# Another aim for the count of kept keys, and the flag of bad rows reduced by GpSimd

## The edit

The count at which the threshold aims grows by one. The marks of bad rows are reduced over the partitions by GpSimd, with the maximum, in place of the product with a column of ones on TensorE; TensorE's waits for the flag go, and VectorE reads the result from SBUF. GpSimd takes the new instruction after `turn_to_gaps(k + 1)` and ahead of `pick_near(k, 0)`.

```diff
-AIM = KEEP + 8.5
+AIM = KEEP + 9.5
...
+        bad_all = sb("bad_all", [P, R])
...
+                def share_bad(s):
+                    m = SE * g + plan.search0[s]
+                    pool.wait_ge(bad_ready, PRIMED + m + 1)
+                    pool.sem_inc(pool_turns)
+                    nc.gpsimd.partition_all_reduce(bad_all[:], bad[:], P, RMAX).then_inc(flag_ready, 1)
...
                     if k + 1 < NB:
                         turn_to_gaps(k + 1)
+                    if 0 <= k - 1 < NB and plan.search[k - 1]:
+                        share_bad(k - 1)
                     if k < NB and plan.search[k]:
...
                 def turn_inverse(s):
                     pe.wait_ge(inverse_ready, PRIMED + NB * g + s + 1)
                     pe.wait_ge(share_ready, PRIMED + NB * g + s)
-                    if s and plan.search[s]:
-                        pe.wait_ge(flag_read, PRIMED + SE * g + plan.search0[s] + 1)
...
-                    pe.wait_ge(flag_read, PRIMED + SE * g + (plan.search0[t] if t >= 1 else 0))
...
-                def raise_flag(s):
-                    n = SE * g + plan.search0[s]
-                    pe.wait_ge(f_read, PRIMED + T * g + s + 1)
-                    pe.wait_ge(bad_ready, PRIMED + n + 1)
-                    pe.matmul(ps_x[0:1, 0:R], ones[:], bad[:], start=True, stop=True).then_inc(flag_ready, 1)
...
-                    if 0 <= k - 1 < NB and plan.search[k - 1]:
-                        if k >= 2:
-                            pe.wait_ge(share_ready, PRIMED + NB * g + k - 1)
-                        raise_flag(k - 1)
...
-                    V.tensor_copy(flag[:, 0:R], ps_x[0:1, 0:R]).then_inc(flag_read, 1)
+                    V.tensor_copy(flag[:, 0:R], bad_all[0:1, 0:R]).then_inc(flag_read, 1)
```

More of the change, by code:

```diff
@@ L715, in attention_program @@
         floor_sb = sb("floor_sb", [P, 2])
-        ones = sb("at_ones", [P, 1])
         part_max = sb("part_max", [P, R, 2])
@@ L746, in attention_program @@
         consts_in = sem("at_consts_in")
-        ones_ready = sem("at_ones_ready")
         qk_in = sem("qk_in")
@@ L854, in _ @@
         def _(pool):
-            nc.gpsimd.memset(ones[:], 1.0).then_inc(ones_ready, 1)
             with pool.Fori(0, G) as g:
@@ L897, in _ @@
             pe.wait_ge(consts_in, PRIMED + 16 * 7)
-            pe.wait_ge(ones_ready, PRIMED + 1)
             with pe.Fori(0, G) as g:
```

## The program it belongs to

```python
draft = jnp.einsum('bhqd,bhkd->bhqk', qr, kr)
draft = draft + jnp.where(causal_future, neg, 0)
num_remain = max(min(Sq, MIN_REMAIN), Sq - int(Sq * MASK_OUT))
_, draft_indices = jax.lax.top_k(draft, num_remain)
...
scores = jnp.einsum('bhqd,bhkd->bhqk', qr, kr) / np.sqrt(HD) + mask
attn = jax.nn.softmax(scores, axis=-1)
out = jnp.einsum('bhqk,bhkd->bhqd', attn, v)
```

## Baseline

| what | value |
| --- | --- |
| device time, median of 3 | 5817.07 us (5805.12 to 5820.57) |
| the profiled execution | 5824.95 us |
| its span in the profile | 5823.2 us |
| TensorE matmul busy | 3902.4 us (67%) |
| VectorE busy | 3880.8 us (67%) |
| ScalarE busy | 3159.7 us (54%) |
| GpSimd busy | 1684.9 us (29%) |
| VectorE's scans of bisections, line 1249 | 124 of them |
| VectorE's reads of the flag, line 1226 | 120 of them |

### One profiled run, no edit

One profiled execution on the slowest core, in us unless ns is written; L12 is line 12 of the kernel. 1 busy time (PEld: TensorE's weight loads), 2 busy tenths in 40 slices (PEclk: granted clock), 3 DMA queues, 4 the chain that ended last, 5 costly groups with the idle time before them and its releaser, 6 DMA issues. The chain is left out here.

```text
span 5823.2 us, 88724 instructions
## 1 busy us (share of the span) xinstructions
PE 3902.4 (67%) x22724; PEld 2210.2 (38%) x22724; DVE 3880.8 (67%) x16089; ACT 3159.7 (54%) x5196; POOL 1684.9 (29%) x1119
## 2 busy tenths in 40 slices
PE   6488887776537754775547667767764477577679
PEld 5344443334324432343224433433442234334434
DVE  2222223888678867886778768868886788688831
ACT  1011112787448744885448657856873487478710
POOL 0000001453224322442224234424431244244300
PEclk8788887667556765676656756765675567666789
DMA  2301011001100010001000110010001000100034
GB/s 93 123 37 44 37 44 49 21 17 33 33 11 17 24 42 15 16 21 44 18 11 17 32 35 21 21 43 21 21 21 42 16 16 21 47 21 16 25 127 137
DMA packets 135205, 210.95 MB, mean 36 GB/s; under 512 B 30265, under 2 KB 97349, under 8 KB 130117
## 3 DMA queue, kind: packets, MB, share of 16 engines
q1 hardware_dynamic: 85510, 154.09, 8.0%
q10 hardware_dynamic: 49120, 50.71, 2.5%
HBM read 151.53 MB, written 53.22 MB: 35 GB/s over the span
## 5 line engine op out<-in xcount | busy, mean ns | idle before, releaser
L882 POOL TENSOR_TENSOR near<-side,gap 128x512 f32<-128x512 fp8e4 (+14 forms) x480 | 1070.6, 2247 | 2236.0 <-DVE gap L1265 1500.8
L1044 ACT ACTIVATE junk<-gap,thr 128x512 fp8e4<-128x512 f32 (+14 forms) x960 | 1204.9, 1255 | 313.9 <-DVE thr L1164 272.4
L912 PE MATMUL at_ps_s<-at_kt,at_qt 32*128 32x512 f32 (+3 forms) x2560 | 979.1, 899 | 416.2 <-DVE gap L1132 374.6
L944 PE MATMUL at_ps_o<-pt,v_sb 128*32 128x128 f32 x8704 | 533.2, 323 | 677.2 <-ACT pt L1028 674.1
L1179 DVE MAX8 cand<-near 128x8 f32<-128x128 f32 (+20 forms) x5280 | 931.7, 252 | 79.5 <-POOL near L882 69.7
L1132 DVE TENSOR_SCALAR_CACHE_REDUCE gap<-at_ps_s 128x1024 f32<-128x1024 f32 (+7 forms) x768 | 670.5, 910 | 342.9 <-PE at_ps_s L919 184.1
L1028 ACT ACTIVATE pt<-at_ps_t 128x512 f32<-128x512 f32 x1088 | 629.0, 593 | 374.6 <-PE at_ps_t L932 374.0
L932 PE MATMUL at_ps_t<-at_id_sb,gap 128*128 128x128 f32 x4352 | 776.8, 317 | 0.0
L1044 ACT ACTIVATE side<-gap,thr 128x512 fp8e4<-128x512 f32 (+14 forms) x480 | 601.1, 1252 | 311.2 <-DVE thr L1169 289.9
L1056 ACT ACTIVATE exps<-gap 128x512 f32<-128x512 f32 (+14 forms) x480 | 529.7, 1150 | 382.1 <-DVE gap L1265 380.8
L1265 DVE SCALAR_TENSOR_TENSOR gap<-gap,cut,exps 128x512 f32<-128x512 f32 (+14 forms) x480 | 653.1, 1415 | 107.7 <-DVE flag L1228 76.0
(11 more groups left out here) (167 smaller groups left out, 3632.5 us busy)
## 6 DMA issues: line engine op xcount, KB each, us to landing
f_xt<-xt_d SPq DMA_DIRECT2D x128, 512.0 KB
qk_d<-qk SPq DMA_DIRECT2D x16, 1024.0 KB, 3.9
xin<-x SPq DMA_DIRECT2D x16, 512.0 KB, 4.0
xt_d<-xt ACTq DMA_DIRECT2D x16, 512.0 KB, 2.7
h_xt<-xt_d ACTq DMA_DIRECT2D x4, 2048.0 KB, 14.2
w_sb<-wqk SPq DMA_DIRECT2D x8, 1024.0 KB, 6.7
at_kt<-qk_d SPq DMA_DIRECT2D x8, 1024.0 KB, 6.7
at_qt<-qk_d SPq DMA_DIRECT2D x128, 64.0 KB, 2.8
```

What stands on the lines that cost most here:

```text
L882: nc.gpsimd.tensor_tensor(near[:, r % 2, 0:n], side[:, r, 0:n], gap_of(s, r, n), ALU.mult).then_inc(near_ready, 1)
L912: mm = pe.matmul(ps_s[:, ch % 2, k:k + w], qt[rows, s % 4], kt[rows, k0 + k:k0 + k + w], start=True, stop=not diagonal, skip_group_check=True)
L944: mm = pe.matmul(ps_o[HD * r:HD * (r + 1), 0:P], v_sb[:, j], pt[:, b % 2, bass.ts(r, P)], start=(j == 0), stop=(j == plan.tile[s]), skip_g ...
L1044: nc.scalar.activation(signs, gap_of(s, r, N), ACT.Sign, bias=thr[:, s % 3, r:r + 1], scale=-ODD, accum_out=sums[:, s % 2, n, r:r + 1], sa ...
```

## Forecast, written ahead of the run

The prediction took VectorE to set the pace in attention and summed 5817 - 300 + 180 + 19 - 25 = about 5690 us. It predicted 5680 us, between 5500 and 5900.

## Measured

Slower: a run takes 15.1% more time than it did.

The changed kernel takes 6693.45 us (median, 6689.54 to 6695.49) against 5814.91 us: ratio 1.151, 95% interval 1.149 to 1.153. It is slower by 878 us, and the profiled execution took 6689.54 us.

What follows compares the result with a forecast made beforehand.

Steps and rivals of the forecast that it cites:

- VectorE's pace and its bisections: In attention VectorE sets each step's pace; bisecting 4 bad heads costs 300 us, at 65, 65, 73 and 89 us plus ends.
- the new aim leaves two of four bisections: In attention's threshold search, the longer surplus leaves two bad heads at about 90 us each: 300 us off, 180 back.
- most of the four were rows that fell short: In the search, more than half of the four bad heads were taken as short, that side lying nearer (8.5 against 14.5).
- the reduction hides behind 3.25 us of VectorE's other work: From last `bad` write to flag read, GpSimd's reduction hides except in each group's last step: at most 8 x 2.4 = 19 us.
- the 2.65 us that VectorE waited for the router's reduction: Wait at the only relative of the new reduction, over 64 partitions, after which VectorE went on; 2.65 us.
- TensorE's freed waits: In attention TensorE no longer stops for `bad`, 85 us in all; not the limit there, so counted as 25 us gained.
- The rival given for the slower side: Crowded pieces were already the main cause; longer surplus makes six bad heads at 90 us, about 6050 us; slower 0.26.

## Looking back

### Why the prediction was wrong

The prediction said 5680 us, and the kernel took 6693 us. The main cause: GpSimd alternates in every step between `partition_all_reduce` and elementwise products, each change leaves it idle for 5.5 to 7.7 us, and both changes begin behind a wait on the step's path. A pair of configuration instructions (`MODIFY_POOL_CONFIG`, 11 ns each) marks where a change begins; where such a pair stands without a change of kind, as at the head of seven groups in the kernel before, the next instruction follows in 0.1 us. With the aim changed and the reduction left on TensorE the kernel took 5576.9 us, so the reduction on GpSimd costs 1117 us. With a plain copy at its place, behind the same wait, that cost was gone (5495.8 us). With two idle instructions in each step, a reduction of zeros ahead of the wait for the marks and a 128x4 product right behind the real reduction, both changes start early, though as often, and 1018 of the 1117 us were gone (5675.2 us). The large part is the change back, which the path took in full behind the weights: started early by itself it gave back 682 us, about 6 us for each of 112 steps. The change to the reduction, behind the marks, partly hides under VectorE's other work: started early by itself it gave back 300 us, 2.5 us for each of 120.

On such a gap the Trainium skill (GPSIMD Engine Reference, section 2.1, Instruction dispatch) states that the first call to a freshly loaded kernel of GpSimd pays about 6 us for loading its code, "with no visible profile instruction". This case's trace agrees in size, with 5.5 to 6.5 us from the configuration to the reduction, and shows 6.6 to 7.7 us on the way back; here the gap comes at every change, two in a step. That it is code that is moved is the page's word; no run here shows what is moved.

Point by point:

- That VectorE's pace and its bisections cost what was counted: right. Four bisections were put at 300 us, of which the three that went were 225 us; with the aim alone 233 us were measured.
- That the new aim leaves two of four bisections and so gives a net 120 us: right in direction, off in size. One was left, and the aim gave 233 us. That most of the four were rows that fell short was an assumption about the data; the runs show the number, not the kind.
- That the reduction hides behind 3.25 us of VectorE's other work and costs at most 19 us: this is the step that failed, and 1117 us were measured in its place. It took the 2.65 us that VectorE waited for the router's reduction as the price of one. The trace of the kernel before had what was needed to see otherwise, line 352 and, at the start of attention, line 868:

```profile
L352 POOLq MODIFY_POOL_CONFIG  x2: 11/11/11, 231.5 to 231.6; - x2
L352 POOL PARTITION_ALL_REDUCE peak_all<-peak x1: 373/373/373, 237.3 to 237.3; - x1
```

```profile
L868 POOL TENSOR_SCALAR gap<-gap,row_max x8: 364/526/687, 977.2 to 980.8; 128x128 f32<-128x128 f32 x4, 128x512 f32<-128x512 f32 x4
L868 POOLq MODIFY_POOL_CONFIG  x2: 11/11/11, 969.1 to 969.1; - x2
```

  The router's configuration ran at 231.5 us, 3.6 us before the data were there (235.07), so the 2.65 us were the tail of a change of 5.8 us that had begun earlier. The same wait was 0.5 us in the changed kernel and 3.5 us in the one with both idle instructions, so it was no stable price either. And the first elementwise instruction after it, in attention, came 8.1 us behind its own configuration. The change back had no term in the sum at all. By these two rows a step pays about 6.2 us less the 3.25 us of cover for the flag, and up to 8.1 us for the first product: 120 x 3.0 + 112 x 8.1, about 1260 us at most, where 1117 were measured.
- That TensorE's freed waits give 25 us: too much. About 6 us can be put down to them, of 86 us of waits. TensorE waited there, but VectorE did not wait for TensorE.
- The rival given for the slower side, that the longer surplus makes six heads bad (6050 us), named the wrong mechanism: one head was bad.

### What to carry to other kernels

Before an instruction moves to an engine that is mostly idle, look at what that engine runs before and after it, and count the change between two kinds of instruction both ways, from the configuration instruction to the first start. A price read off a wait is a price only if the work began when the wait did; a single call early in a kernel can hide most of its own. Where the change can't be avoided, start it before the wait with an idle instruction of the kind that comes next, and check in the trace that the configuration instruction has moved.

### What the runs showed of the hardware

- `partition_all_reduce` of 128x4 itself runs 0.39 us. In the changed kernel the change to it took 5.5 to 6.5 us from its configuration instruction (120 times, median 5.7), the change back to a product 6.6 to 7.7 us (112 times, median 7.0). At the start of attention the change back took 8.1 us in the kernel before.
- The router's reduction, over 64 partitions, began 3.5 us behind its configuration instruction in the changed kernel and 5.7 us in the kernel before; what makes the difference isn't shown.
- A pair of configuration instructions with no change of kind cost 0.08 to 0.10 us (seven times in the kernel before).
- A 128x4 copy on GpSimd ran 0.25 us directly behind the reduction with no configuration instruction, and one ran 0.19 us between elementwise instructions; a product of the same size behind the reduction needed the change. A memset of 128x1 ran at 956.07 us in the kernel before, between the router's reduction and the change back at 969.1 us, with no configuration instruction either. Other instructions weren't tried.
- GpSimd's idle time during a change is told as "issue", or as released by whichever event came last (here a probe of ScalarE), since configuration instructions are not in the timeline; the view of one line shows them.
